# Top-4 weights of 14 of 32 expert units: spread by SBUF-to-SBUF transfers in place of TensorE products

**Profile.** How to read it: one execution, slowest core, us unless ns; L and a number is a source line. 1 busy time by engine, 2 the same in 40 slices (tenths; PEclk the granted TensorE clock), 3 DMA queues, 4 the chain that set the end, 5 groups by cost and what they waited for, 6 DMA issues and landing times.

```text
span 630.5 us, 9137 instructions
## 1 busy us (share of the span) xinstructions
PE 613.6 (97%) x3440; PEld 514.5 (82%) x3440; DVE 527.1 (84%) x506; ACT 426.9 (68%) x430; POOL 7.7 (1%) x17
## 2 busy tenths in 40 slices
PE   7989999999999999999999999999999999999897
PEld 4758888888878888888888888888888887995564
DVE  6988999999789988888888888888888884675774
ACT  4767888888577677677776677676776772361562
POOL 1000000000000000000000000000000000100000
PEclk9999999999999999999999999999999999999999
DMA  8997999997768999999999999998999995565000
GB/s 314 415 427 300 403 371 380 373 380 295 282 274 339 385 367 372 365 362 361 366 360 372 345 363 370 377 368 336 371 375 357 373 377 210 197 238 214 1 2 26
DMA packets 22928, 201.18 MB, mean 319 GB/s; under 512 B 2805, under 2 KB 3445, under 8 KB 8442
## 3 DMA queue, kind: packets, MB, share of 16 engines
q1 hardware_dynamic: 22906, 200.89, 82.2%
HBM read 200.48 MB, written 0.39 MB: 319 GB/s over the span
## 4 chain that ended last, share of the span: by engine, by line
PE 73%; DVE 9%; ACT 7%; issue 5%; DMA 4%; SPq 1%; POOL 0%; POOLq 0%; DVEq 0%; ACTq 0%
PE ps L1323 20%; PE ps L1324 19%; PE ps L1325 19%; DMA raw<-stream_d 4%; ACT whi L482 3%; DVE wlo L825 3%; PE ps L1631 2%; PE ps L1698 2%; PE ps L1806 2%; DVE wlo L888 1%; PE ps L1821 1%; ACT whi L488 1%; PE ps L1813 1%; DVE yb L1013 1%; DVE eb L990 1%
## 5 line engine op out<-in xcount | busy, mean ns | idle before, releaser
L825 DVE TENSOR_TENSOR wlo<-raw,whi 128x3072 fp32r<-128x3072 f32 (+4 forms) x103 | 333.0, 3234 | 43.0 <-ACT whi L482 42.2
L482 ACT ACTIVATE whi<-raw 128x3072 fp32r<-128x3072 f32 (+3 forms) x103 | 276.3, 2683 | 60.2 <-PE ps L1325 59.1
L1323 PE MATMUL ps<-whi,xTh 128*128 128x512 f32 (+2 forms) x420 | 163.6, 390 | 1.2 <-DVE wlo L825 0.7
L1324 PE MATMUL ps<-wlo,xTh 128*128 128x512 f32 (+2 forms) x420 | 158.4, 377 | 0.0
L1325 PE MATMUL ps<-whi,xTl 128*128 128x512 f32 (+2 forms) x420 | 158.3, 377 | 0.0
L1323 PE MATMUL ps<-whi,oTh 128*128 128x384 f32 x290 | 99.4, 343 | 0.3 <-DVE wlo L888 0.3
L1325 PE MATMUL ps<-whi,oTl 128*128 128x384 f32 x290 | 97.4, 336 | 0.0
L1324 PE MATMUL ps<-wlo,oTh 128*128 128x384 f32 x290 | 97.4, 336 | 0.0
L1323 PEld LDWEIGHTS ps<-whi,xTh 128*128 128x128 f32 x420 | 78.9, 188 | 16.7 <-DVE wlo L825 1.3
L1325 PEld LDWEIGHTS ps<-whi,xTl 128*128 128x128 f32 x420 | 78.7, 187 | 15.9
L1324 PEld LDWEIGHTS ps<-wlo,xTh 128*128 128x128 f32 x420 | 78.9, 188 | 14.1
(11 more groups left out here) (309 smaller groups left out, 592.4 us busy)
## 6 DMA issues: line engine op xcount, KB each, us to landing
raw<-stream_d SPq DMA_DIRECT2D x110, 1536.0 KB, 8.4
raw<-stream_d SPq DMA_DIRECT2D x18, 768.0 KB, 12.5
raw<-stream_d SPq DMA_DIRECT2D x3, 512.0 KB, 5.7
hTs<-rows_d SPq DMA_DIRECT2D x4, 384.0 KB, 10.5
gqm<-rows_d SPq DMA_DIRECT2D x4, 384.0 KB, 11.0
raw<-stream_d SPq DMA_DIRECT2D x1, 1472.5 KB, 5.9
raw<-stream_d SPq DMA_DIRECT2D x1, 1280.0 KB, 7.7
pa<-rows_d SPq DMA_DIRECT2D x3, 384.0 KB, 11.7
```

Of the source, the lines that this page charges most:

```text
L482: nc.scalar.activation(whi[:, k % S, 0:n], raw[:, k % R, 0:n], ACT.Copy).then_inc(hi_ready, 1)
L825: V.tensor_tensor(wlo[:, k % S, 0:n], raw[:, k % R, 0:n], whi[:, k % S, 0:n].bitcast(F32), ALU.subtract).then_inc(lo_ready, 1)
L1323: mm(out, sh, wh, start=first, stop=False, skip_group_check=shared)
L1324: mm(out, sh, wl, start=False, stop=False, skip_group_check=shared)
```

**Starting point.**

| what | value |
|---|---|
| median time of 3 runs | 632.87 us |
| profiled execution: its time, its span | 632.26 us, 630.5 us |
| granted TensorE clock, mean | 1.0 |
| TensorE busy | 613.6 us (97%) |
| VectorE busy | 527.1 us (84%) |
| ScalarE busy | 426.9 us (68%) |
| DMA queue of SyncE | 200.89 MB, 82.2% of 16 engines' span |
| units loop, first to last start of the multiply (L1304) | 596.6 to 621.7 us |

**Reference program.**

```python
z = jnp.einsum('nd,sdr->nsr', xf, P)                  # 128 x 8 x 16
scores = jnp.einsum('nsr,smr->nsm', z, C)             # 128 x 8 x 64
topv, topi = jax.lax.top_k(scores, K)                 # K = 4
w = jax.nn.softmax(topv, axis=-1)
h = jax.nn.gelu(jnp.einsum('nsr,nskrh->nskh', z, W1g) + b1g)     # W1g = W1[s, topi], h = 32 wide
yl = jnp.einsum('nskh,nskhr->nskr', h, W2g) + b2g
comb = jnp.einsum('nskr,nsk->nsr', yl, w).reshape(128, 128)
out = jax.nn.gelu(comb @ G1 + g1b) @ G2 + g2b
```

**Change tried.** The transposed weights are also made in a plain form (`wTf`, 128 rows x 512 columns in SBUF, one row per expert of a group): eight products with the identity into PSUM bank 4 and a copy by ScalarE after the gelu of unit 5. For the odd units from 5 to 31 (`SENT`) SyncE issues one DMA each, which reads the unit's four rows of `wTf` 32 times each and writes 128 rows x 512 columns (2 KB a row, 256 KB) into one of four places in SBUF; a place is filled again when its unit has been weighted. VectorE multiplies these units by the place, the other 18 (`MADE`) by the product in PSUM as before. The three PSUM banks now serve the 18 alone, and their products wait for the multiply three places back in that order.

```diff
-SPREAD = (5, 4, 7)
+SPREAD = (5, 7, 4)
+SENT = tuple(range(5, 32, 2))
+MADE = tuple(u for u in range(32) if u not in SENT)
+PLACES = 4
+        wTf = eb[:, 0:512]
+        sent_to = [part_of(L1 + 8, 512 * i, 512) for i in range(PLACES)]
 # SyncE, ahead of the store of the output
+            sp.wait_ge(wTf_copied, 1)
+            sp.wait_ge(w_ab_ready, 4)
+            for i, u in enumerate(SENT):
+                b, g = 2 * (u // 4) + u % 2, u % 4 // 2
+                if i >= PLACES:
+                    sp.wait_ge(weighted, SENT[i - PLACES] + 1)
+                rows = wTf[64 * g + 4 * b:64 * g + 4 * b + 4, :]
+                sp.dma_start(sent_to[i % PLACES], rows.unsqueeze(1).broadcast_to([4, 32, 512])).then_inc(sent_in[i % PLACES], 16)
 # ScalarE
-            for u in range(3, UNITS):
+            for u in range(3, 6):
+                gelu(u, u % 4)
+            act.wait_ge(wTf_out, 1)
+            copy(wTf, ps[:, 4, :], wTf_copied)
+            for u in range(6, UNITS):
                 gelu(u, u % 4)
 # VectorE, weigh_hidden
-                dve.wait_ge(spread_out, u + 1)
+                if u in SENT:
+                    k = SENT.index(u)
+                    dve.wait_ge(sent_in[k % PLACES], 16 * (k // PLACES) + 16)
+                    made = sent_to[k % PLACES]
+                else:
+                    k = MADE.index(u)
+                    dve.wait_ge(spread_out, k + 1)
+                    made = ps[:, SPREAD[k % 3], :]
-                V.tensor_tensor(b, b, ps[:, SPREAD[u % 3], :], ALU.mult).then_inc(weighted, 1)
+                V.tensor_tensor(b, b, made, ALU.mult).then_inc(weighted, 1)
 # TensorE, spread_weights
+                k = MADE.index(u)
+                if k >= 3:
+                    pe.wait_ge(weighted, MADE[k - 3] + 1)
-                mm(ps[:, SPREAD[u % 3], :], expand[:, b * P:(b + 1) * P], wTs[:, 512 * g:512 * g + 512],
+                mm(ps[:, SPREAD[k % 3], :], expand[:, b * P:(b + 1) * P], wTs[:, 512 * g:512 * g + 512],
 # TensorE, ahead of the loop
             spread_weights(0)
+            for g in range(2):
+                for s in range(4):
+                    at = 256 * g + 64 * s
+                    ins = mm(ps[64 * g:64 * g + 64, 4, s * P:(s + 1) * P], ww[:, at:at + 64], ident[:], start=True, stop=True)
+            ins.then_inc(wTf_out, 1)
+            pe.wait_ge(wT_copied[1], 1)
             spread_weights(1)
-            pe.wait_ge(wT_copied[1], 1)
-            spread_weights(2)
...
+            pe.wait_ge(wTf_copied, 1)
+            spread_weights(2)
             for u in range(0, UNITS, 2):
                 pe.wait_ge(weighted, u + 2)
                 for v in (u + 3, u + 4):
-                    if v < UNITS:
+                    if v in MADE:
                         spread_weights(v)
```

More of the change, by code:

```diff
@@ L319, in build @@
         spread_out = sem("spread_out")
+        wTf_out = sem("wTf_out")
+        wTf_copied = sem("wTf_copied")
+        sent_in = [sem(f"sent_in{i}") for i in range(PLACES)]
         weighted = sem("weighted")
```

**Outcome.** The edit cost 7.8% of the run time.

The changed kernel takes 683.2 us (median of 4 runs, 681.92 to 683.97) against 632.93 us: the ratio is 1.0783, with a 95% interval of 1.0757 to 1.0808. It is 50 us slower. The profiled execution took 681.92 us, with a span of 680.1 us and a mean granted TensorE clock of 0.95.

The account below looks back on a forecast made before the run. The prediction took TensorE to set the loop's pace before, and the transfers after: first bytes near 599.6, 14 x 9.8 = 137 us to about 737, then 0.7 us multiply, 8.1 and 2.4 us, giving 748 us, range 641 to 765.

Parts of the forecast that it names:

- What bounds the loop: Last expert layer: TensorE sets the pace, a pair of units taking 0.48 + 0.56 + 0.67 us; VectorE needs 1.37 of 1.71 us.
- what the spread products are worth: Units loop: one spread product of about 0.24 us fewer in each of 14 pairs, at most 3.3 us saved.
- some 1.7 us at the start: Ahead of the loop: eight added products of 128 columns, about 1.3 us, and a ScalarE copy; about 1.7 us.
- transfers that cost nothing: Not-slower case: sixteen engines at full rate, 0.6 us per transfer, hidden behind four places; 631.3 us; chance of faster 0.13.
- one engine's share of the fastest loads: Transfers' source: four neighbouring rows read repeatedly give at most 26.7 GB/s, from 427 GB/s shared by 16 engines.
- transfers of 9.8 us, one behind the other: Units loop: 262 KB at 26.7 GB/s, sharing all engines, 14 x 9.8 = 137 us, last landing near 737.
- The other slow case, four engines at full rate: Transfers in the loop: 2.45 us each, 14 take 34 us, time 645 us; slower in all had chance 0.82.
- the time around the span: End of the kernel: 2.4 us between span and time, added after the 8.1 us that follow the last multiply.

**Why the prediction was right in direction and wrong in size.**

**What bounds the loop, and what the spread products are worth: held.** The prediction said that TensorE sets the pace and that taking one spread product from a pair saves about 0.24 us, less some 1.7 us at the start; with transfers that cost nothing it gave 631.3 us. With the transfers and their waits left out the kernel took 630.5 us (ratio 0.9968, 0.9947 to 0.9990), and a pair 1.46 us in place of 1.71. The gain that the change aims at is 2 us.

**The main cause of the measured 50 us: held in kind.** The kernel is slower because VectorE waits 49.5 us in the loop for transfers that read four neighbouring rows. The prediction said that four such rows, read over and over, give no more than one engine's share of the fastest loads, 427 / 16 = 26.7 GB/s. As long as all four engines of a transfer read the same four rows, they moved 25 GB/s together, 10.5 us for the 262 KB of a transfer, where a pair of units needs 1.46 us. That the neighbourhood of the rows does it is shown by a kernel that only read rows four partitions apart: 102 GB/s with the same four engines, 2.57 us per transfer and 655.4 us. The Trainium skill, "SBUF — State Buffer", section "Door 1: The DMA port swizzle", puts four neighbouring partitions on one port, with 27.6 GB/s measured; the 25 GB/s here are within a tenth of it.

**What failed: transfers of 9.8 us, one behind the other.** The prediction added them up to 14 x 9.8 = 137 us and so came to 748 us. The 14 transfers took 599.3 to 670.1 = 71 us, 5.1 us each in the mean: the second landed 9.7 us after the first, the third 8.4 us later, the fourth 5.3, and the others 2.5 to 4.5 us apart. The step took it that transfers which share the engines follow one another as blocks, and so never read at once. But they read different groups of rows, and up to four are in flight. With the same four rows for every transfer the quickening was gone: 10.5 us for each from start to end, 25 GB/s throughout, and 763.2 us, above the 748 forecast. So the rate rises because different rows are read at once.

The single 2 KB packets in the trace of the changed kernel show the engines getting out of step. From 611 to 617.5 us all of them took about 300 ns, at 25 GB/s together. From 623.3 to 625 us 22 took 84 ns, as nearly all do with rows four apart, and the other 21 about 150 or 300 ns: one engine reads alone while the others still crowd, at 51 GB/s together. From 626.7 to 627.7 us all took 84 or about 148 ns, at 76 GB/s. The packets do not name the transfer to which they belong. The difference of the two sums, 137 - 71 = 66 us, is the whole miss of 748 - 683 = 65 us.

**The other slow case, four engines at full rate, 2.45 us per transfer and 645 us: the second limit behind the first.** The DMA share stayed at 0.23 to 0.25 from 602 to 660 us, so a transfer that reads four rows uses four engines. With rows four partitions apart this limit is the one that is left: 2.57 us per transfer, 25.5 GB/s for each engine, longer than the 1.46 us of a pair. With sixteen rows read eight times the share was 0.87 and the time 636.1 us. The Trainium skill, "DMA: Bandwidth & Descriptors", section "Why a DMA increments its semaphore by 16 and not by 1", has a transfer split over the largest number of engines, up to 16, that divides the slowest dimension of both sides, here 4 of 4 and 128; the shares agree. The measured 683 us lies between 748 and 645 us, but neither sum describes it: the kernel began at the rate of the first and moved towards that of the second.

**Small terms: the clock, and the time around the span.** TensorE, busy 0.56 of 8 us between 602 and 610 us, was granted 0.77 there and 0.50 (1.2 GHz) in the stretches from 610 to 670. Behind the loop this cost about 1 us: from the end of the last multiply to the end of the span it was 8.1 us before and 680.1 - 670.9 = 9.2 us after. In the loop a pair took 2.9 us at this clock (643.48 to 646.41), about as long as the late transfers; one of the 14 multiplies ended a wait for ScalarE's gelu behind TensorE (2.7 us), the others a wait for DMA. What the clock cost in the loop was not measured by itself. The 2.4 us that the prediction put between span and time pair the median time with the span of another execution; the profiled one before gives 632.26 - 630.5 = 1.8 us.

**What to carry to other kernels.**

Price an SBUF-to-SBUF broadcast by the rows that it reads, not by the rows that it writes: how many engines the source's rows give it, and how many of those engines meet at the same group of neighbouring rows. Here 256 KB cost 10.5 us from the same four neighbouring rows, 2.6 us from four rows four partitions apart, and no more than 1.5 us from sixteen rows while transfers from both halves of the partitions were in flight. And compare that with what is replaced: a TensorE product of 0.23 us, worth 2 us over the loop, is a small prize for transfers that take longer than the step they must hide behind.

**What the runs showed of the hardware that was not expected.**

Queued transfers on the same engines do not simply follow one another: with sources in different places the changed kernel's rate rose from 25 to 82 GB/s within the loop, on a share of a quarter. The share of busy DMA engines does not tell their rate either: four engines at a share of 0.23 to 0.28 moved 25 GB/s or 102, and sixteen moved 102 GB/s at 0.90 and about 180 at 0.87, where the fastest loads moved 427. An engine that waits for a crowded source counts as busy: its packets of 2 KB took 300 ns in place of 84.
